# Unread identity products on TensorE ahead of a decayed attention

**Profiler page.** The page is one execution under the profiler, slowest core; times in us unless marked ns, Lnnn a source line. Parts: engine busy times, 40 slices in busy tenths (PEclk is TensorE's granted clock), DMA queues, the critical chain, the costliest instruction groups (busy, mean ns, idle before and its releaser), DMA issues. The chain is left out here.

```text
span 543.2 us, 10494 instructions; the slowest of 8 cores (533.9 to 543.2 us)
## 1 busy us (share of the span) xinstructions
PE 479.2 (88%) x3627; PEld 306.0 (56%) x3627; DVE 419.3 (77%) x916; ACT 369.6 (68%) x690; POOL 238.5 (44%) x376
## 2 busy tenths in 40 slices
PE   2918999999999999989898999899787888887997
PEld 2612443444444433546687666576646777776886
DVE  3699899999999988477786639676799799983423
ACT  4761888888898888676422656785476789974630
POOL 4257687666677987710000000024003888953200
PEclk9965999999999999999999999999999799999888
DMA  5056845752420001200000000000720000000000
GB/s 151 15 147 181 268 128 123 232 131 80 118 72 3 2 2 24 95 2 2 0 1 1 2 1 1 0 2 1 261 95 1 1 0 2 2 0 1 0 1 10
DMA packets 9732, 29.29 MB, mean 54 GB/s; under 512 B 2512, under 2 KB 3536, under 8 KB 9296
## 3 DMA queue, kind: packets, MB, share of 16 engines
q1 hardware_dynamic: 7948, 26.20, 16.2%
q10 hardware_dynamic: 1348, 1.90, 1.1%
q0 software_dynamic: 384, 0.53, 0.4%
HBM read 23.38 MB, written 5.24 MB: 53 GB/s over the span
## 5 line engine op out<-in xcount | busy, mean ns | idle before, releaser
L1211 DVE CUSTOM_DVE_ANT_0 attention_arena<-bank,attention_arena 128x1024 f32<-128x1024 f32 x128 | 150.2, 1222 | 10.0 <-PE bank L1061 7.9
L1238 ACT ACTIVATE attention_arena<-bank 128x512 f32<-128x512 f32 x256 | 138.7, 593 | 27.2 <-PE bank L1084 11.9
L983 POOL TENSOR_TENSOR attention_arena<-attention_arena 128x256 f32<-128x256 f32 x128 | 76.7, 614 | 34.0 <-DVE attention_arena L1211 32.4
L1135 PE MATMUL bank<-attention_arena 128*32 128x256 f32 x1024 | 81.8, 391 | 0.3
L2293 POOL TENSOR_TENSOR scaled_low<-ffn_tile,scaled_high 128x512 fp32r<-128x512 f32 x8 | 10.3, 1292 | 136.4 <-ACT scaled_high L2357 136.4
L115 PE MATMUL bank<-ident 128*128 128x128 f32 x488 | 63.1, 280 | 0.1
L115 PEld LDWEIGHTS bank<-ident 128*128 128x128 f32 x488 | 60.0, 196 | 3.2 <-issue 2.1
L2811 POOL TENSOR_TENSOR mixer_arena<-mixer_arena 128x1536 f32<-128x1536 f32 x15 | 51.7, 3450 | 6.6 <-ACT mixer_arena L2739 6.6
L1135 PEld LDWEIGHTS bank<-attention_arena 128*32 128x32 f32 x1024 | 20.2, 108 | 37.4 <-ACT attention_arena L1238 27.3
L1061 PE MATMUL bank<-attention_arena 64*128 64x512 bf16 x128 | 27.2, 422 | 13.6 <-DMA attention_arena<-k_parts 8.9
L1110 PE MATMUL bank<-attention_arena 51*128 51x256 bf16 x384 | 37.7, 274 | 0.8 <-ACT attention_arena L1238 0.4
(11 more groups left out here) (421 smaller groups left out, 1012.8 us busy)
## 6 DMA issues: line engine op xcount, KB each, us to landing
late<-exp_w SPq DMA_DIRECT2D x1, 4694.5 KB, 15.5
ffn_tile<-ffn_w SPq DMA_DIRECT2D x2, 1536.0 KB, 8.2
attention_arena<-q_parts SPq DMA_DIRECT2D x16, 96.0 KB
ffn_tile<-q_parts SPq DMA_DIRECT2D x16, 96.0 KB
attention_arena<-before_folded SPq DMA_DIRECT2D x8, 144.0 KB
attention_arena<-q_folded SPq DMA_DIRECT2D x7, 144.0 KB
attention_arena<-after_folded SPq DMA_DIRECT2D x7, 144.0 KB
att_tile<-att_w SPq DMA_DIRECT2D x1, 908.0 KB, 7.7
```

What stands on the lines that cost most here:

```text
L983: nc.gpsimd.tensor_tensor(own(k), own(k), t.rowmax[:, k % 32:k % 32 + 1].broadcast_to([P, 2 * P]), ALU.subtract).then_inc(z.lowered, 1)
L1135: mm = nc.tensor.matmul(pv[32 * h:32 * (h + 1), :], t.vstat[g % 2][:, j, h, :], t.probsT[:, b % PROBS, h // 2, h % 2, :], start=(s == 0), ...
L1211: nc.vector.tensor_tensor_reduce(weighted(k), score[k % 2][:, :], t.decay[:, start:start + T], 1.0, NEG, ALU.mult, ALU.max, t.rowmax[:, k ...
L1238: nc.scalar.activation(t.probsT[:, b % PROBS, e].rearrange("p q t -> p (q t)"), tiles[tile_of(b, e) % 3], ACT.Exp).then_inc(z.emptied, 1)
```

**Timings so far.**

| | before |
|---|---|
| time, median of 3 runs | 539.99 us (539.41 to 541.36) |
| profiled execution: time; span of its slowest core (core 4) | 545.06 us; 543.2 us |
| spans of the 8 cores | 533.9 to 543.2 us |
| mean granted TensorE clock, core 4 | 0.956 |
| VectorE / TensorE / ScalarE busy, core 4, 60 to 65 us | 5.00 / 5.00 / 4.69 of 5 us |
| the two score products of a unit, at 54.10 us and at 57.22 us | 0.61 us and 0.39 us |
| eight transposes of the first block, at 52.25 us | 1.92 us |
| first exponentials of ScalarE, core 4 | 55.49 us |

**Reference program.**

```python
q = (x @ Wq.T + bq).reshape(B, T, H, hd)
k = (x @ Wk.T + bk).reshape(B, T, H, hd)
v = (x @ Wv.T + bv).reshape(B, T, H, hd)
scores = jnp.einsum('bqhd,bkhd->bhqk', q, k) * scale
idx = jnp.arange(T)
lag = jnp.abs(idx[:, None] - idx[None, :]).astype(jnp.float32)
decay = jnp.exp(-alpha * lag * DT)
scores = scores * decay
attn = jax.nn.softmax(scores, axis=-1)
out = jnp.einsum('bhqk,bkhd->bqhd', attn, v).reshape(B, T, D)
return out @ Wo.T + bo
```

**Patch.** TensorE gets seven unread products of a bf16 identity with 512 columns behind each of the four steps counted by `folded` and behind the first step of `third3`, three behind the second step of `third3`, nine behind the scores of units 0 and 1, six in unit 0 and three in each of units 1 to 8 (before: one in each of units 2 to 8). They write to columns of a bank that no one reads then.

```diff
+            def stay_awake(times):
+
+                for _ in range(times):
+                    nc.tensor.matmul(m.bank[3][:, SUP:2 * SUP].rearrange("p (i c) -> p i c", c=P), m.ident16[:, :],
+                                     m.ident16[:, :].unsqueeze(1).broadcast_to([P, SUP // P, P]), start=True, stop=True)
+
             head.on_tensor(pe)
+            for folded in range(1, 5):
+                pe.wait_ge(z.folded, folded)
+                stay_awake(7)
+            pe.wait_ge(z.third3, 1)
+            stay_awake(7)
+            pe.wait_ge(z.third3, 2)
+            stay_awake(3)
             for k in range(AHEAD):
                 scores(k)
+            stay_awake(9)
             for k in range(UNITS + LAG + BEHIND):
                 if k == LAG:
                     pe.wait_ge(z.constants, V_SAVED)
@@
                 if k + AHEAD < UNITS:
                     scores(k + AHEAD)
-                if 2 <= k < LAG:
-                    nc.tensor.matmul(m.bank[3][:, SUP:2 * SUP].rearrange("p (i c) -> p i c", c=P), m.ident16[:, :],
-                                     m.ident16[:, :].unsqueeze(1).broadcast_to([P, SUP // P, P]), start=True, stop=True)
+                if k < LAG:
+                    stay_awake(3 if k else 6)
```

**Forecast.** VectorE was taken to pace the changed stretch at 1.14 us a unit, with ScalarE's store issues fixing the second wait. The first wait's gain of up to 1.1 us is given back: 0 to -0.3 us, so 539.8 us, range 538.2 to 542.0.

**After the run.** New time over old: 1.007, so slower.

| | before | changed |
|---|---|---|
| time, median | 540.66 us (4 executions, 539.41 to 541.36) | 544.91 us (4 executions, 544.79 to 545.35) |
| ratio, 95% interval | | 1.007 (1.0036 to 1.0105) |
| profiled execution: time; span of its slowest core | 545.06 us; 543.2 us (core 4) | 544.79 us; 543.0 us (core 0) |
| spans of the 8 cores in it | 533.9 to 543.2 us | 532.9 to 543.0 us |
| spans of its cores never granted 0.81 | 533.9 to 538.6 us | 532.9 to 538.8 us |

What follows compares the result with a forecast made beforehand.

Steps and rivals of the forecast that it cites:

- The clock stays full while the folded parts are made and through the first units: Lead-in folding: seven added products, 1.5 us, nearly fill a folded step of 1.7 us, so the clock should stay full.
- Three products and the scores fit into VectorE's 1.14 us a unit: Units after the folding: three products and the scores take about 0.9 us a unit, under VectorE's 1.14; nothing is late.
- Full clock shortens VectorE's first wait by up to 1.1 us: Before the unit at 54.86 us: transposes of 1.92 us and scores of 0.61 us shrink, saving up to 1.1 us.
- The gain is given back in VectorE's second wait, which grows: Before the unit at 57.77 us: ScalarE issues stores until 55.45 us, so this 0.95 us wait grows instead.
- the sum of the lead-in: Net effect of the change on the time, after the second wait takes back the first's gain: 0 to -0.3 us.
- slower by over 0.5%: Whole kernel, chance 0.11: late loads let the clock fall, 1.76 us a unit over eight units, about 543.5 us.

**Why the prediction missed.**

**The main cause of the measured 4.3 us is not in the changed stretch.** It is a granted clock of 0.81 on a pair of cores during the last 38 us, the experts' products, which costs such a core 5.8 us (542.2 against 536.4 us in the mean of the kernel before). The profile of the changed kernel shows it on two cores, and the spans of its three other executions (one or two cores at 541.8 to 543.5 us, the rest at or below 539.7 us) say the same; the four timed executions of the kernel before, at 539.4 to 541.4 us, had none. In the two profiles the other cores end alike, at 532.9 to 538.8 us with the change and at 533.9 to 538.6 us without. And the difference did not come again. When both kernels were run again side by side, unchanged, the kernel before had such cores in 12 of 14 executions and the changed one in 6 of 7 (those with a core above 546 us left out), and the ratio was 0.9995 (0.9964 to 1.0026). That the change brings the low clock is thus not borne out. What chooses the pair in one execution stays open, and so does why the kernel before had low cores in only 1 of 5 executions of the first measurement, where the changed one had them in 4 of 4.

Point by point:

- *The clock stays full while the folded parts are made and through the first units.* Right from 33 us on, on all eight cores: 1.00 from 45 to 50 us where it had been 0.50. With only the products in the units added, the clock of core 2 came back only at about 48 us, and VectorE waited 1.95 us for it; with the products before the units alone, the clock of core 2 fell to 0.50 again at 45 us. Here neither part alone held the clock.
- *Three products and the scores fit into VectorE's 1.14 us a unit.* Right: 0.82 us for three (estimated at 3 x 0.22), with a score pair of 0.39 us overlapping their start, and VectorE busy 5.00 of 5 us.
- *Full clock shortens VectorE's first wait by up to 1.1 us.* Right in kind, too large: from 1.32 to 0.71 us, 0.61 us. The eight transposes did not shrink as much as I had assumed, 1.92 us became 1.49 us: at full clock the last of them waits 0.37 us for GpSimd, a path that the prediction left out.
- *The gain is given back in VectorE's second wait, which grows, since ScalarE's issues of the stores set the unit behind it.* Right in what sets the unit: it starts 2.31 to 2.33 us after ScalarE's last issue, on all eight cores with and without the change. But the growth isn't seen: in the mean of eight cores the second wait was 0.79 us before and 0.51 us with the change, because ScalarE's last issue came 0.9 us earlier in that execution. That time moves as much between executions of one kernel, so it isn't put down to the change, but that the change leaves it alone was assumed and isn't shown to within a microsecond. Nor is the distance fixed on every core: in another profile with the lead-in unchanged (half of the last experts' products left out) it was 2.49 and 2.80 us on two of eight cores, where the second wait was gone, and there full clock could gain a little.
- *Predicted 539.8 us within 538.2 to 542.0 us; measured 544.91 us.* Wrong, and the step that failed is the one that carried the sum of the lead-in, "0 to -0.3 us", over to the time of the slowest core. I took the median of three executions as the level from which the sum starts, and took no account of the profiled execution, which was 5 us longer. The time has two levels here, about 540.5 and about 544.8 us, by whether any core is granted 0.81 at the end (executions with a core above 546 us left aside), and the profile of the kernel before showed both: a time of 545.06 us, with a granted clock of 0.8 in the last three of 40 slices on its slowest core, beside a median of 539.99 us. A range that holds either should have gone up to 545.5 us, and the chance of "slower by over 0.5%" should have been that of the upper level coming up more often in the changed kernel's executions than in the others.

**What to carry to other kernels.**

Read the granted clock of every stage in the profiled execution, on every core, before taking a median of three as the level. This program, on all cores and with a stage of unbroken TensorE work, has two levels of the slowest core, and four executions of one kernel fell on one of them and four of the other kernel on the other, with an interval that excludes 1. A difference of that size is to be looked for in the cores that carry it: compare the cores without the low clock, here 536.4 against 536.3 us. And full clock for an engine that waits is worth only what the next waits leave of it: here 0.6 us of the first wait was gained, and the unit behind the second still started 2.32 us after ScalarE's last issue of stores.

**What the runs showed of the hardware that was not expected.**

- The low clock comes in pairs (0 and 1, 2 and 3, 4 and 5, 6 and 7). Over 37 executions of the kernel before, both cores of a pair were at 540 us or more 70 times, one alone 4 times, neither 74 times.
- It has more than one onset. At 505 to 507 us, some 5 us into the experts' products, it costs 5.8 us; with half of these products left out it was seen from about 396 us on, and the six cores with it ended at 536.1 to 537.2 us, 12 us after the free ones.
- TensorE's clock can stay at 0.50 with TensorE busy 5.00 of 5 us by the profile, as in the kernel before from 45 to 50 us with one product and a score pair a unit. With six products in the first unit and three in the next, from 43.45 us on, it rose at about 48 us.
